# Softmax sums spread in single precision by four 32-column strips, and two projections that change places in the accumulation banks

## The chip, the cores and the metric

The kernel runs on 1 core of a Trainium2 chip. The metric is the device time of one execution in microseconds (us). Three executions of the kernel before took 1384.79, 1388.55 and 1388.83 us, median 1388.55 us. Engines are called by the profile's names: PE (TensorE; PEld are its weight loads), DVE (VectorE), ACT (ScalarE), POOL (GpSimd) and SP (SyncE, which issues the DMAs here).

## The reference

```python
# attention: x is (4, 1024, 128), 16 heads of 64
q, k, v = (split_heads(x @ w) for w in (w_q, w_k, w_v))
attn = softmax(einsum('bnqd,bnkd->bnqk', q, k) * 64 ** -0.5, axis=-1)
o = einsum('bnqk,bnkd->bnqd', attn, v)           # heads joined: (4, 1024, 1024)
y = o @ w_proj + b_proj + x
y = layernorm(y, eps=1e-6) * ln_gamma + ln_beta
x1 = layernorm(x + y)
# feed-forward, hidden size 384, weights are integers / 127
h = silu(x1 @ w_gate.T) * (x1 @ w_up.T)
out = layernorm(x1 + h @ w_down.T)
```

## The kernel before

The attention is done for 32 pairs of heads: 4 batches of 1024 tokens by 8 pairs, two heads of 64 filling the 128 partitions. The loop over pairs, `pair(p, behind, last)`, is written out once for each engine, and the engines meet only in semaphores. In round p of that loop PE does this for the pairs p, n = p+1, q = p-1 and r = p-2:

- the head of a round: the projections of K and Q of pair n (`project`, L730; f16 in a high and a low part, six matmuls each), the output projection of pair r (`project_o`, L836, single precision), and the projection of V of pair n (L737);
- 16 steps. A step makes one tile of scores of pair n, of which only the row maxima are kept (`max_tiles`, L777, reduced by DVE at L997), and one tile of scores of pair p (`score`, L797 and L802) for both heads. ACT takes the exponential of it (L581) into a ring of 8 slots, `probs`;
- behind step 8 and step 15 eight steps of the product with V (`weigh`, L817, single precision). Each head has 64 columns of PE's array and its own partitions of the result;
- behind the first eight of these, the spread of the softmax sums of pair q (`spread_sum`, L828).

The sums: POOL adds the exponentials over the 8 key tiles into `prob_sum` (L468), 14 additions a round. This leaves sums over keys still divided over 128 partitions. Before the change ACT copies each half of it to f16 (`split_sum`, L597), DVE makes the f16 rest (L1019), and PE multiplies both parts by a 128 x 64 matrix of ones (L828), so that the total of each query stands in 64 partitions of a bank. ACT copies these (L603), SP takes one row of each head to 128 partitions by DMA (L363), DVE inverts them (L1014), and SP sends the inverse to memory and back to all partitions (L371, L376). DVE multiplies the result of `weigh` by it (`norm_o`, L1028); two rounds later than the scores PE projects it and DVE adds it to `y_tok` (`add_y`, L1033).

The accumulation memory has 8 banks of 512 columns. Banks 0 to 3 are a ring of two slots of 1024 columns; its users in order are K, O (the output projection), V, and S0 to S15 with SPREAD between S8 and S9. Each user waits for who read the slot before. Banks 4 to 7 carry the maxima tiles in turn: bank 4 is also the result of `weigh`, banks 5 and 6 (`side`) take the projection of Q, and banks 4 and 5 together are called `late`.

The order of an engine's instructions is the order of the code, and nothing else sets it. In the last round (pair 31) DVE takes over one head of POOL's additions. Then come the groups of the feed-forward part, with the sums and the output projection of the last pair between them.

## Time and profile before

| | |
|---|---|
| median of the runs | 1388.55 us (1384.79 to 1388.83) |
| the profiled execution: its time / its span | 1387.39 us / 1385.5 us |
| PE busy, all L817 | 455.2 us in 2048 records |
| the four groups L797 (three) and L802, and L777 | 194 to 197 us each |
| POOL L468, additions | 1119.8 us in 448 instructions |
| DVE L997, maxima | 589.0 us in 512 |
| DVE L1019, f16 rest of the sums | 125.9 us in 64, 1968 ns each |
| ACT L597, f16 copy of the sums | 66.9 us in 64, 1047 ns each |
| ACT L603, copy of the spread sums | 32.7 us in 32, 1022 ns each |
| PE L828, spread | 33.9 us in 256 records |

A matmul in single precision stands in the trace as two records, an f16 one as one. A record's length contains the way through the array, and the next matmul begins before it ends, so PE's cost is read from start to start. The loop over pairs runs from about 58 us to 1280 us of the span. What follows is the feed-forward part.

### The profile page before, as it was taken

The page shows a single profiled execution, that of the slowest core. Times are in us where ns is not written, and L with a number is a line of the kernel's source. Part 1 is how long each engine was busy: PE and PEld are TensorE (multiplying, and loading weights), DVE is VectorE, ACT ScalarE, POOL GpSimd, SP SyncE. Part 2 cuts the span into 40 slices and gives each one's busy share as a digit, 9 for nine tenths or more (in the row PEclk, how much of TensorE's full clock was granted, in tenths as well). Part 3 has the DMA queues.
Part 4 walks back from the last instruction along what each step waited for, and adds up shares of the span by engine and source line. Part 5 has one row for each costly group of instructions (what it writes and reads, how often), then busy time and mean ns, then how long its engine had stood idle before and what let it go on. Part 6 is the DMA issues. An engine that isn't in the chain of part 4 may idle for free.

```text
span 1385.5 us, 23701 instructions
## 1 busy us (share of the span) xinstructions
PE 1322.4 (95%) x9481; PEld 574.9 (41%) x9481; DVE 1030.1 (74%) x1048; ACT 816.1 (59%) x911; POOL 1200.8 (87%) x566
## 2 busy tenths in 40 slices
PE   3799999999999999999999999999999999998786
PEld 2234434444444443444444444344444444432454
DVE  5767777777787777777778777777777877776774
ACT  3355566665566556666556655666655665556344
POOL 6299999999999999999999999999999999999563
PEclk9799999999999999999999999999999999999899
DMA  4000000000000000010000000010000000000011
GB/s 150 7 9 24 24 24 24 14 28 24 24 24 24 25 24 24 24 32 10 24 24 24 24 25 24 24 40 17 10 25 24 24 24 24 19 19 17 2 39 38
DMA packets 44013, 35.79 MB, mean 26 GB/s; under 512 B 21377, under 2 KB 38913, under 8 KB 43905
## 3 DMA queue, kind: packets, MB, share of 16 engines
q1 hardware_dynamic: 42096, 31.93, 8.2%
q10 hardware_dynamic: 1808, 2.36, 0.5%
q8 instruction: 75, 1.23, 0.4%
q14 instruction: 34, 0.27, 0.1%
HBM read 23.33 MB, written 2.36 MB: 19 GB/s over the span
## 4 chain that ended last, share of the span: by engine, by line
PE 79%; DVE 9%; POOL 6%; ACT 4%; issue 1%; DMA 1%; POOLq 0%; ACTq 0%; DVEq 0%; SPq 0%
PE ps L817 30%; PE ps L797 23%; PE ps L802 8%; PE ps L777 7%; PE ps L730 6%; POOL prob_sum L468 4%; DVE q_lo L986 3%; DVE y_tok L1033 3%; ACT q_hi L546 2%; PE ps L828 2%; DVE tile_max L997 1%; POOL rstd L490 1%; PE ps L920 1%; PE ps L929 1%; ACT x_split L656 1%
## 5 line engine op out<-in xcount | busy, mean ns | idle before, releaser
L468 POOL TENSOR_TENSOR prob_sum<-prob_sum,probs 128x1024 f32<-128x1024 f32 (+1 forms) x384 | 971.0, 2529 | 55.0 <-POOL prob_sum L468 0.5
L997 DVE TENSOR_REDUCE tile_max<-ps 128x2 f32<-128x1024 f32 x512 | 589.0, 1215 | 197.0 <-PE ps L777 193.3
L581 ACT ACTIVATE probs<-ps 128x1024 f32<-128x1024 f32 x512 | 523.5, 1024 | 52.8 <-PE ps L802 23.3
L817 PE MATMUL ps<-probs,v_slot 128*64 128x512 f32 x2048 | 455.2, 595 | 0.0
L817 PEld LDWEIGHTS ps<-probs,v_slot 128*64 128x64 f32 x2048 | 153.9, 137 | 263.0 <-issue 244.0
L777 PE MATMUL ps<-k_hi,q_hi 64*128 64x512 f16 x1024 | 197.1, 382 | 12.1 <-DVE tile_max L997 11.8
L468 POOL TENSOR_TENSOR prob_sum<-probs 128x1024 f32<-128x1024 f32 (+1 forms) x64 | 148.8, 2326 | 65.7 <-ACT probs L581 65.7
L588 ACT ACTIVATE o_raw<-ps 128x512 f32<-128x512 f32 x64 | 38.2, 598 | 280.1 <-PE ps L817 280.1
L797 PE MATMUL ps<-q_hi,k_hi 64*128 64x512 f16 x1024 | 194.8, 377 | 4.4 <-DVE y_tok L1033 1.3
L797 PE MATMUL ps<-q_hi,k_lo 64*128 64x512 f16 x1024 | 194.2, 376 | 0.0
L797 PE MATMUL ps<-q_lo,k_hi 64*128 64x512 f16 x1024 | 194.2, 376 | 0.0
L802 PE MATMUL ps<-m_tile,ones 64*128 64x512 f16 x1024 | 194.2, 376 | 0.0
L1019 DVE TENSOR_TENSOR sum_split<-prob_sum,sum_split 128x1024 f16<-128x1024 f32 x64 | 125.9, 1968 | 37.8 <-ACT sum_split L597 37.7
L797 PEld LDWEIGHTS ps<-q_hi,k_hi 64*128 64x128 f16 x1024 | 49.2, 93 | 145.2 <-ACT probs L581 122.0
L1028 DVE TENSOR_TENSOR o_norm<-o_raw,row_inv 128x1024 f32<-128x1024 f32 x32 | 104.3, 3260 | 0.8 <-DMA row_inv<-inv_dram 0.8
L730 PE MATMUL ps<-x_slot,w_slot 128*128 128x512 f16 x372 | 87.2, 385 | 0.3 <-ACT wd_t L621 0.3
L777 PEld LDWEIGHTS ps<-k_hi,q_hi 64*128 64x128 f16 x1024 | 49.5, 94 | 89.2 <-DVE tile_max L997 24.1
L992 DVE SCALAR_TENSOR_TENSOR k_lo<-ps,k_hi 128x1024 f16<-128x1024 f32 x32 | 39.2, 1225 | 56.0 <-ACT k_hi L552 56.0
L802 PEld LDWEIGHTS ps<-m_tile,ones 64*128 64x128 f16 x1024 | 49.8, 94 | 60.7
L797 PEld LDWEIGHTS ps<-q_lo,k_hi 64*128 64x128 f16 x1024 | 49.8, 94 | 60.6
L558 ACT ACTIVATE v_slot<-ps 128x1024 f32<-128x1024 f32 x32 | 32.7, 1023 | 66.8 <-PE ps L737 66.8
L836 PE MATMUL ps<-wp_slot,o_norm 128*128 128x128 f32 x512 | 64.3, 280 | 5.2 <-DVE o_norm L1028 3.2
(93 smaller groups left out, 948.8 us busy)
## 6 DMA issues: line engine op xcount, KB each, us to landing
row_inv<-inv_dram SPq DMA_DIRECT2D x64, 256.0 KB, 3.7
w_slot<-w_split SPq DMA_DIRECT2D x31, 192.0 KB, 2.2
x_tok<-in_L_attn_x_dram SPq DMA_DIRECT2D x4, 512.0 KB, 13.3
x_slot<-x_split SPq DMA_DIRECT2D x4, 512.0 KB, 3.0
wp_slot<-in_L_attn_w_proj_dram SPq DMA_DIRECT2D x32, 64.0 KB, 2.0
out_dram<-x_split SPq DMA_DIRECT2D x8, 256.0 KB, 2.3
m_tile<-max_rows SPq DMA_DIRECT2D x64, 2.0 KB
sum_t<-row_sum SPq DMA_DIRECT2D x64, 4.0 KB, 2.0
```

What stands on the lines that cost most here:

```text
L468: pool.tensor_tensor(tot, a, probs[:, kt, heads, :], ALU.add).then_inc(summed, 1)
L581: act.activation(probs[:, step % KT, :, :], ring_of(f"S{step}").rearrange("p (h n) -> p h n", h=2), ACT.Exp).then_inc(exped, 1)
L730: mm = pe.matmul(dst[:, c * 512:(c + 1) * 512], w[:, wp, :], x_hl[:, xp, c * 512:(c + 1) * 512], start=t == 0, stop=t == 2)
L777: mm = pe.matmul(couple_of(m)[:, h * 512:(h + 1) * 512], q_hi[n.parity][ROWS[h], qt * 128:(qt + 1) * 128], k_hi[n.parity][ROWS[h], half * ...
L797: pe.matmul(dst[:, h * 512:(h + 1) * 512], k[s][ROWS[h], keys], q[s][ROWS[h], queries], start=t == 0, stop=False)
L802: mm = pe.matmul(dst[:, h * 512:(h + 1) * 512], ones[ROWS[h], :], m_tile[s][ROWS[h], queries], start=False, stop=True)
L817: mm = pe.matmul(o_ps[ROWS[h], :], v_slot[p.parity][:, kt, ROWS[h]], probs[:, kt, h, :], start=kt == 0, stop=kt == KT - 1)
L836: mm = pe.matmul(dst[:, t * D:(t + 1) * D], o_norm[:, t * 128:(t + 1) * 128], wp_slot[q.parity][:, :], start=True, stop=True)
L986: dve.scalar_tensor_tensor(out=q_lo[n.parity][:, :], in0=side, scalar=Q_SCALE, in1=q_hi[n.parity][:, :], op0=ALU.mult, op1=ALU.subtract).t ...
L997: dve.tensor_reduce(tile_max[:, m // 2::KT, m % 2], couple_of(m).rearrange("p (h n) -> p h n", h=2), AX_X, ALU.max).then_inc(row_max, 1)
L1019: dve.tensor_tensor(sum_split[:, 1, c, :, :], prob_sum[q.parity][:, c, :, :], sum_split[:, 0, c, :, :], ALU.subtract).then_inc(sum_low, 1)
L1028: dve.tensor_tensor(o_norm[:, :], o_raw[r.parity][:, :], row_inv[:, :], ALU.mult).then_inc(o_normed, 1)
```

## The change

- `spread_sum` now multiplies `prob_sum` itself, in single precision, by a new 128 x 32 matrix of ones, `ones_wide`. There are four matmuls, for two halves of the queries and two heads, each with its own 32 columns of the array and its own 32 partitions of one bank (`SUM_ROWS`). `split_sum` is gone on ACT and DVE, and with it the buffer and two semaphores.
- The totals stand in 512 columns instead of 1024: ACT's copy (`keep_sum`) halves, and SP fetches them with four DMAs of 64 partitions instead of two of 128.
- The projection of Q goes to the ring's slot that O had; O goes to `late` (banks 4 and 5). The order on PE stays. The waits change with the banks: the first maxima tile waits for `q_high`, no more for `q_low`; O waits for `o_kept` and `row_max`; the second maxima tile waits for `y_added`, and S0 no more.

```diff
+SUM_ROWS = ((slice(0, 32), slice(32, 64)), (slice(64, 96), slice(96, 128)))
...
-        RING_USERS = ["K", "O", "V", "S0", "S1", "S2", "S3", "S4", "S5", "S6", "S7", "S8", "SPREAD", "S9", "S10", "S11",
+        RING_USERS = ["K", "Q", "V", "S0", "S1", "S2", "S3", "S4", "S5", "S6", "S7", "S8", "SPREAD", "S9", "S10", "S11",
...
-                for h in range(2):
-                    sp.dma_start(sum_t[:, h, :], row_sum[64 * h:64 * h + 1, :].rearrange("a (p t) -> a p t", p=128))\
-                      .then_inc(sum_t_here, 16)
+                for c in range(2):
+                    for h in range(2):
+                        row = SUM_ROWS[c][h].start
+                        sp.dma_start(sum_t[ROWS[c], h, :], row_sum[row:row + 1, :].rearrange("a (p t) -> a p t", p=64))\
+                          .then_inc(sum_t_here, 16)
...
+            pool.memset(ones_wide[:, :], 1.0).then_inc(consts, 1)
...
                         if kt == 1 and behind == 2:
-                            pool.wait_ge(sum_low, p.times(2, -2))
+                            pool.wait_ge(sum_spread, p.times(1, -1))
...
-                act.activation(row_sum[:, :], src, ACT.Copy).then_inc(sum_kept, 1)
+                act.activation(row_sum[:, :], src[:, 0:GROUP], ACT.Copy).then_inc(sum_kept, 1)
...
-                    if step == 7 and behind:
-                        split_sum(q, 1)
-                    if step == STEPS - 1 and not last:
-                        split_sum(p, 0)
...
-                elif before == "O":
-                    pe.wait_ge(y_added, r.times(1, 1))
+                elif before == "Q":
+                    pe.wait_ge(q_low, n.times(1, 1))
...
                 if m == 0 and not first:
-                    pe.wait_ge(q_low, n.times(1, 1))
+                    pe.wait_ge(q_high, n.times(1, 1))
...
+                if m == 1 and not first and n.number >= 3:
+                    pe.wait_ge(y_added, n.times(1, -2))
...
+                if kt == 0 and c == 0 and last:
+                    pe.wait_ge(y_added, p.times(1, -1))
...
-                pe.wait_ge(sum_high, q.times(2, 2))
-                pe.wait_ge(sum_low, q.times(2, 2))
+                pe.wait_ge(summed, q.times(2 * ADDS, 2 * ADDS))
...
                 for c in range(2):
-                    for part in (1, 0):
-                        for h in range(2):
-                            mm = pe.matmul(dst[ROWS[h], c * 512:(c + 1) * 512], ones[:, 0:64],
-                                           sum_split[:, part, c, h, :], start=part == 1, stop=part == 0)
+                    for h in range(2):
+                        mm = pe.matmul(dst[SUM_ROWS[c][h], 0:GROUP], ones_wide[:, :], prob_sum[q.parity][:, c, h, :],
+                                       start=True, stop=True)
...
                 if behind == 2:
-                    ring_free(p, "O", absent)
-                    project_o(r, ring_of("O"))
+                    pe.wait_ge(o_kept, p.times(2))
+                    pe.wait_ge(row_max, n.times(MAXJ))
+                    project_o(r, late)
```

PE, the head of a round, before (L730 are K and then Q, L836 is O, L737 V, L777 the maxima tile, L797 and L802 the scores):

```order
L730 MATMUL ps<-x_slot,w_slot 128x512 [waits row_max]
L730 MATMUL ps<-x_slot,w_slot 128x512 x5
L836 MATMUL ps<-wp_slot,o_norm 128x128 [waits wp_here1,o_normed,exped]
L836 MATMUL ps<-wp_slot,o_norm 128x128 x7
L737 MATMUL ps<-w_slot,x_slot 128x128 [waits k_low]
L737 MATMUL ps<-w_slot,x_slot 128x128 x23
L777 MATMUL ps<-k_hi,q_hi 128x512 [waits m_rows,k_high,q_low]
L777 MATMUL ps<-k_hi,q_hi 128x512
L797 MATMUL ps<-q_hi,k_hi 128x512 [waits k_low,q_low,y_added]
```

The same place after (L716 is Q, L823 O, L723 V, L762 the maxima tile, L782 and L787 the scores):

```order
L716 MATMUL ps<-x_slot,w_slot 128x512 [waits exped]
L716 MATMUL ps<-x_slot,w_slot 128x512 x5
L823 MATMUL ps<-wp_slot,o_norm 128x128 [waits o_normed,wp_here1,row_max,o_kept]
L823 MATMUL ps<-wp_slot,o_norm 128x128 x7
L723 MATMUL ps<-w_slot,x_slot 128x128 [waits k_low]
L723 MATMUL ps<-w_slot,x_slot 128x128 x23
L762 MATMUL ps<-k_hi,q_hi 128x512 [waits m_rows,k_high,q_high]
L762 MATMUL ps<-k_hi,q_hi 128x512
L782 MATMUL ps<-q_hi,k_hi 128x512 [waits k_low,q_low]
L782 MATMUL ps<-q_hi,k_hi 128x512
L782 MATMUL ps<-q_hi,k_lo 128x512 x2
L787 MATMUL ps<-m_tile,ones 128x512 [waits m_here1]
L787 MATMUL ps<-m_tile,ones 128x512
L762 MATMUL ps<-k_hi,q_hi 128x512 [waits y_added,o_kept]
```

No matmul changed its place here. The wait for `y_added` moved from the first score (L797) to the second maxima tile, eight matmuls later.

DVE, from the maxima of a round to the next round's K, before:

```order
L1033 TENSOR_TENSOR y_tok<-ps,y_tok 128x1024 [waits projected]
L997 TENSOR_REDUCE tile_max<-ps 128x2 [waits max_scores] x9
L1019 TENSOR_TENSOR sum_split<-prob_sum,sum_split 128x1024 [waits sum_high]
L997 TENSOR_REDUCE tile_max<-ps 128x2 [waits max_scores] x4
L1014 RECIPROCAL inv_t<-sum_t 128x16 [waits inv_in_dram,sum_t_here]
L997 TENSOR_REDUCE tile_max<-ps 128x2 [waits max_scores] x3
L1007 TENSOR_REDUCE max<-tile_max 128x16 [waits m_turned,row_max]
L1019 TENSOR_TENSOR sum_split<-prob_sum,sum_split 128x1024 [waits sum_high]
L1028 TENSOR_TENSOR o_norm<-o_raw,row_inv 128x1024 [waits projected,o_kept,inv_here]
```

And after:

```order
L1016 TENSOR_TENSOR y_tok<-ps,y_tok 128x1024 [waits projected]
L986 TENSOR_REDUCE tile_max<-ps 128x2 [waits max_scores] x13
L1003 RECIPROCAL inv_t<-sum_t 128x16 [waits inv_in_dram,sum_t_here]
L986 TENSOR_REDUCE tile_max<-ps 128x2 [waits max_scores] x3
L996 TENSOR_REDUCE max<-tile_max 128x16 [waits m_turned,row_max]
L1011 TENSOR_TENSOR o_norm<-o_raw,row_inv 128x1024 [waits projected,o_kept,inv_here]
```

Two of DVE's instructions are gone in each round; the others keep their order. The reciprocal still stands behind the thirteenth maximum.

## Rows read from the trace of the kernel before

**Rows 1.** The page, busy time of each engine, share of the span.

```profile
PE 1322.4 (95%) x9481; PEld 574.9 (41%) x9481; DVE 1030.1 (74%) x1048; ACT 816.1 (59%) x911; POOL 1200.8 (87%) x566
```

**Rows 2.** Chain of waits, 600 to 642 us: start, length, what.

```profile
630.19 1.03 ACT q_hi L546
...
631.24 1.22 DVE q_lo L986
632.47 1.14 DVE y_tok L1033
```

**Rows 3.** Waits, whole span: us in total, times, longest.

```profile
PEld ps L797 <- DVE y_tok L1033: 11.8, 30, 1.5
```

**Rows 4.** Timeline of PE, head of a round: start, length, what.

```profile
633.21 0.39 PE L777 MATMUL ps<-k_hi,q_hi 64*128 64x512 f16 x2
633.65 0.39 PE L797 MATMUL ps<-q_hi,k_hi 64*128 64x512 f16 x2
...
634.53 0.38 PE L777 MATMUL ps<-k_hi,q_hi 64*128 64x512 f16 x2
```

**Rows 5.** Timeline of PE around the spread.

```profile
604.46 0.38 PE L802 MATMUL ps<-m_tile,ones 64*128 64x512 f16 x2
604.77 7.09 PE L817 MATMUL ps<-probs,v_slot 128*64 128x512 f32 x32
611.69 1.03 PE L828 MATMUL ps<-sum_split,ones 128*64 128x512 f16 x8
612.65 0.39 PE L777 MATMUL ps<-k_hi,q_hi 64*128 64x512 f16 x2
```

**Rows 6.** Timeline of PE, feed-forward: single precision over all 128 columns.

```profile
1319.08 1.02 PE L920 MATMUL ps<-k_hi,wg_t 128*128 128x512 f32 x2
1319.94 1.02 PE L920 MATMUL ps<-k_hi,wu_t 128*128 128x512 f32 x2
```

**Rows 7.** Timeline of DVE, one round.

```profile
617.62 0.24 DVE L1014 RECIPROCAL inv_t<-sum_t 128x16 f32<-128x16 f32 x1
...
625.08 3.37 DVE L1028 TENSOR_TENSOR o_norm<-o_raw,row_inv 128x1024 f32<-128x1024 f32 x1
...
633.64 10.46 DVE L997 TENSOR_REDUCE tile_max<-ps 128x2 f32<-128x1024 f32 x9
```

**Rows 8.** Timeline of ACT, one round.

```profile
611.90 0.60 ACT L588 ACTIVATE o_raw<-ps 128x512 f32<-128x512 f32 x1 [4.93 <-PE ps L817]
612.76 1.02 ACT L603 ACTIVATE row_sum<-ps 128x1024 f32<-128x1024 f32 x1 [0.26 <-PE ps L828]
...
633.31 1.02 ACT L558 ACTIVATE v_slot<-ps 128x1024 f32<-128x1024 f32 x1 [2.10 <-PE ps L737]
```

**Rows 9.** Timeline of SP, then the tile sum_t: issue and landing.

```profile
613.81 1.15 SPq L363 DMA_DIRECT2D sum_t<-row_sum  x2
...
DMA to landing us min/median/max: 1.9/2.0/3.1
```

**Rows 10.** Timeline of POOL, an addition after idle time.

```profile
636.91 2.35 POOL L468 TENSOR_TENSOR prob_sum<-probs 128x1024 f32<-128x1024 f32 x1 [1.27 <-ACT probs L581]
```

**Rows 11.** Chain of waits, the last two rounds.

```profile
1213.11 1.03 ACT probs L581
...
1221.71 3.33 POOL prob_sum L468
...
1239.97 3.17 POOL prob_sum L468
...
1259.13 2.08 POOL prob_sum L468
...
1265.86 1.27 POOL prob_sum L468
```

**Rows 12.** Feed-forward: timelines of DVE and PE at the last pair's sums.

```profile
1310.72 2.83 DVE L1019 TENSOR_TENSOR sum_split<-prob_sum,sum_split 128x1024 f16<-128x1024 f32 x2
...
1313.70 1.91 PE L828 MATMUL ps<-sum_split,ones 128*64 128x512 f16 x8 [2.06 <-DVE sum_split L1019]
```

More of the change, by code:

```diff
@@ L588, in keep_o @@
                 act.activation(o_raw[q.parity][:, c * GROUP:(c + 1) * GROUP], o_ps, ACT.Copy).then_inc(o_kept, 1)
-            def split_sum(q, c, last=False):
-                act.wait_ge(summed, q.times(2 * ADDS, (c + 1) * ADDS))
-                if last:
-                    act.wait_ge(summed_late, (c + 1) * ADDS)
-                if not q.begin:
-                    act.wait_ge(sum_spread, q.times(1))
-                act.activation(sum_split[:, 0, c, :, :], prob_sum[q.parity][:, c, :, :], ACT.Copy).then_inc(sum_high, 1)
             def keep_sum(q, src, first):
@@ L609, in _ @@
             split_w(2)
-            keep_q(start)
+            keep_q(start, side)
             split_x(1)
@@ L872, in _ @@
             pe.wait_ge(padded, 3)
-            pe.wait_ge(consts, 1)
+            pe.wait_ge(consts, 2)
             def pair(p, behind, last):
                 n, q, r = p.step(1), p.step(-1), p.step(-2)
-                absent = (("K", "V") if last else ()) + (() if behind else ("SPREAD",)) + (() if behind == 2 else ("O",))
+                absent = (("K", "Q", "V") if last else ()) + (() if behind else ("SPREAD",))
                 if not last:
@@ L938, in group @@
                     pe.wait_ge(h_ready, g.times(HB))
-                    spread_sum(end, late)
+                    spread_sum(end, late, True)
                 if g.number == 4:
@@ L981, in split_x, with part_q @@
                 dve.tensor_tensor(x_split[:, b, 1, :], x_ps[b], x_split[:, b, 0, :], ALU.subtract).then_inc(x_low, 1)
[L983 removed]
+            def part_q(n, src):
                 dve.wait_ge(q_high, n.times(1, 1))
[L986 removed]
+                dve.scalar_tensor_tensor(out=q_lo[n.parity][:, :], in0=src, scalar=Q_SCALE, in1=q_hi[n.parity][:, :],
                                          op0=ALU.mult, op1=ALU.subtract).then_inc(q_low, 1)
@@ L1039, in _ @@
             split_w(2)
-            part_q(start)
+            part_q(start, side)
             split_x(1)
@@ L1053, in pair @@
                 part_k(n, ring_of("K"))
-                part_q(n)
+                part_q(n, ring_of("Q"))
                 if behind == 2:
-                    add_y(r, ring_of("O"))
+                    add_y(r, late)
                 for m in range(MAXJ):
                     max_tiles(n, m)
-                    if m == 8 and behind:
-                        split_sum(q, 1)
                     if m == 12 and behind:
```

47 lines of the change are left out of this document (15 added, 32 removed).

## The prediction

> **What bounds the kernel now.** I read the busy times first [rows 1]: PE is busy for 95% of the span and POOL for 87%; DVE (74%) and ACT (59%) have room. Then the chain of waits inside the loop over pairs: in a round of 38.5 us it lies on PE except for one stretch at the round's head, where it goes over ACT's q_hi, DVE's q_lo and DVE's addition to y_tok [rows 2]. So I read PE's timeline there. The first maxima tile starts at 633.21 and the first score at 633.65, 0.44 us later; further on, one such group follows another in 0.22 us (four of them lie between 633.65 and 634.53) [rows 4]. The extra 0.22 us is the wait of the first score for y_tok, and the list of waits has it 30 times [rows 3], once in each round with an output projection. Everything else that ACT and DVE do in a round is beside PE's work. At the end it is different: from the second exponential of round 30 (1213.1 us) the chain is on POOL's additions, through all of rounds 30 and 31 [rows 11]. What moves PE in rounds 30 and 31 counts for nothing there, what moves POOL counts in full. So: PE decides until 1213 us, POOL to about 1278 us, and in the feed-forward part the engines wait on each other in turn.
>
> **The head of the round.** The order of the matmuls is the same, only the waits change. The first score no longer waits for y_tok. It waits for q_low; q_lo ends with the start of the y_tok addition at 632.47 [rows 2], long before 633.4, where the score can now stand. What is late next? The second maxima tile waits for y_tok (ends at 633.6) and would start at 634.53 - 0.22 = 634.31: free. The second score waits for V, which ACT has at 633.31 + 1.02 = 634.33 [rows 8], and would start at 634.53: free. The maxima tiles wait for DVE, which needs 10.46 / 9 = 1.16 us each, with the first from 633.64 [rows 7], while PE comes every 5 x 0.216 = 1.08 us. The ninth tile would be asked for at 634.31 + 7 x 1.08 = 641.9 and needs seven maxima done, 633.64 + 7 x 1.16 = 641.8. That is free by 0.1 us or less, the thinnest margin in the sum. The output projection now waits for both halves of o_raw of round p-1; the last of them is copied in 0.60 us [rows 8] from the end of the weighing, and K and Q (2.7 us) stand between. So I take the whole 0.22 us. Rounds 2 to 30 are 29: -6.4 us. The bounds are 0 and -6.4; nothing in this edit can cost more than the old wait did, since y_tok itself comes no later.
>
> **The spread.** Before: eight f16 matmuls, from 611.69 to the next group at 612.65, 0.96 us [rows 5]. They run two at a time, one per half of the array's columns: 4 x 0.216 = 0.86, and 0.10 us for the change to row halves. After: four matmuls in single precision. One of them over all 128 columns takes 1319.94 - 1319.08 = 0.86 us [rows 6]. The weighing in two column halves needs 6.92 us (604.77 to 611.69) for 16 such matmuls [rows 5], 0.43 each, so two halves run at once at the full rate of each. For four strips there is no row. Bounds: 0.86 us if all four run together, 1.72 if two do, 3.43 if one does. I take 0.86, since two streams lose nothing against one, and since each half goes on with its own next matmul without waiting for the other, by the same rows. To this comes a change of the array's division that was not there before: the weighing uses column halves, so did the spread, and the new spread uses quarters. A change of division is visible at 604.46 to 604.77: 0.31 us where 0.22 is the step, so 0.09 us [rows 5]. New spread: 0.09 + 0.86 + 0.10 = 1.05, against 0.96: +0.09 us. It counts in rounds 1 to 29, 29 times: +2.6 us.
>
> The Trainium skill ("TensorEngine Tiling (Array Packing)", Key Properties) says that a change of the tiling mode drains the engine. The trace agrees, with the 0.09 us above; without a drain between halves and quarters the sum would be 2.6 us lower.
>
> **The split sums.** ACT loses two copies of 1.05 us and DVE two of 1.97 us in each round. Up to 1213 us PE's work covers both, so this is worth nothing there: the PE rows show no wait for them. POOL adds faster while DVE is quiet, but POOL already waits 1.27 us in every round for the second exponential [rows 10]; its gain becomes idle time. From 1213 us it counts. An undisturbed addition takes 2.35 us [rows 10]. In round 30 the one beside the first split takes 3.33 us, and beside the second split and o_norm two take 3.17 us or a little less, of which I give one to the split [rows 11]: 0.98 + 0.82. In round 31 a half-size addition takes 2.08 us against 1.27 [rows 11]: 0.81. Sum -2.6 us. The bounds are 0 (POOL then waits for exponentials) and -3.4 (both stretched additions go). I expect no wait: PE's last round starts its first score earlier by the whole y_tok wait there, 1.3 to 1.5 us [rows 3], so the exponentials come earlier too.
>
> **Feed-forward.** The last pair's sums are split by DVE in 2.83 us, and PE waits 2.06 us for them [rows 12], with POOL's and DVE's next norm behind the same stretch. The additions themselves ended with round 31, so that wait goes. The bounds are 0 and -2.8; I take -2.1. The spread costs 1.91 us there, as the engine's clock had fallen; the new one costs about as much.
>
> **The sums' way to the inverse.** ACT's copy shrinks from 1.02 to 0.60 us, as o_raw of the same size shows [rows 8], and ends at 613.36. SP then issues four DMAs in place of two, at 1.15 / 2 = 0.575 us each [rows 9]. The last starts at 613.4 + 3 x 0.575 = 615.1 and lands 2.0 us later, at 617.1. DVE asks for it at 617.62 [rows 7]: 0.5 us to spare, cost nothing. Behind the reciprocal stand the last three maxima, and PE's tiles behind these. SP's next DMAs (inverse, maxima rows) begin after 617.8, so nothing queues.
>
> **Sum.** -6.4 + 2.6 - 2.6 - 2.1 = -8.5 us on the profiled execution's 1387.39 us (its span is 1385.5): 1378.9. The median of the runs is 1.2 us above the profiled one, so I forecast 1380.
>
> **Rivals.**
> - The strips do not run four at a time. For it: no row shows four streams, and each takes four bytes per element from all 128 partitions. Against it: two such streams run at full rate [rows 5, 6]. Two at a time cost 0.86 us more in each of 29 rounds, 24.9 us: 1405. One at a time costs 2.57 x 29 = 74.5 us: 1454. This is the case that ends slower. It decides from 0.38 us more per spread on, where 29 x 0.38 = 11 us eat the gain and the noise bound.
> - The strips run together but not at four times the rate. A spread at 1.12 us would cost 0.26 x 29 = 7.5 us more: 1387.5. The Trainium skill ("TensorE: Matmul & The Clock Gate", Measured speedup vs the span model) has 3.07 times for four packed tiles, and 3.43 / 3.07 = 1.12. No row here shows four tiles; the rows for two show a full factor of two, which speaks against it.
> - The gain at the head goes to another wait: DVE's maxima, with a margin under 0.1 us, or V. Then 6.4 us are missing: 1386.4. For it: DVE's 1.16 us against PE's 1.08. Against it: after the first nine tiles DVE catches up during the weighing, so nothing is carried over from round to round.
> - The fourth DMA is late. Landings of up to 3.1 us occur [rows 9]; that would be 0.6 us past DVE's request, of which the last maxima tile can take 0.1. 0.5 x 29 = 14.5 us: 1394.5. Against it: the median is 2.0 us and each DMA is half as large.
>
> **Chances.** Forecast 0.70; strips two or one at a time 0.12; less than fourfold 0.06; gain lost at the head 0.06; late DMA 0.06. Forecast's own range is 1375 to 1385 (drain or not, bounds of the end). Range: 1374 to 1391, which takes in the second and third rival and leaves out about 0.18. This kernel's measurement can tell 0.3%, 4.2 us, from no change: below 1384.4 is faster. Of the forecast 0.03 lies above that. Faster 0.67, within 0.3% 0.15, slower 0.18.
>
> **What would show it.** PE's timeline: first maxima tile to first score 0.22 us instead of 0.44, and no wait for y_tok in the list. End of the weighing to the maxima tile behind the spread: about 1.05 us, with the records of the four strips starting within some tens of ns of each other; starts 0.43 us apart, strip after strip, would be the first rival. A round of 38.35 us. DVE's reciprocal without idle time before it. POOL's idle time per round above 1.27 us, and its two stretched additions of round 30 shorter. In the feed-forward part no wait of PE before the spread. The prediction is wrong if the round is longer than 38.5 us, or if the gain at the end is under 3 us.

## The result, and the profile after

The changed kernel takes 1380.88 us, median of 5 runs (1378.44 to 1381.71); the kernel before, in 5 runs beside and ahead of it, 1386.47 us (1384.79 to 1388.83). The ratio is 0.9946 with a 95% interval of 0.993 to 0.9963: faster by 5.6 us by the medians. The profiled execution of after has 1378.44 us and a span of 1376.6 us, 8.9 us under the span of before.

Busy times of after, from the page:

```profile
PE 1320.7 (96%) x9481; PEld 563.9 (41%) x9481; DVE 868.5 (63%) x984; ACT 742.0 (54%) x847; POOL 1144.1 (83%) x567
```

Against [rows 1]: DVE lost 162 us, ACT 74 and POOL 57, PE 1.7. The span lost 8.9. Nearly all the work that was taken away had stood beside PE. The span's 8.9 us is more than the medians' 5.6: the profiled execution of after is the fastest of its five, that of before lies 0.9 us above its median. To see where the 8.9 us are, I cut the span at the same marks in each kernel. "Start" goes from PE's first matmul to the first maxima tile of round 0, "loop" from there to that tile in round 30 (30 rounds), "POOL" from the first addition of round 30 to the start of the last of the two rstd operations in round 31, "feed-forward" from there to the end of the span. "Round" is a round with nothing unusual, "long rounds" are those that took over 0.1 us more. All in us:

| kernel | start | loop | round | long rounds | POOL | feed-forward |
|---|---|---|---|---|---|---|
| before | 48.74 | 1152.73 | 38.486 | none | 63.23 | 108.0 |
| after | 47.17 | 1152.25 | 38.386 | 39.49, 38.59, 39.26 | 60.62 | 104.0 |
| e1: new banks, old sums | 49.41 | 1146.46 | 38.253 | 38.52 | 63.05 | 109.1 |
| e2: old banks, new sums | 48.59 | 1157.79 | 38.619 | 39.00, 39.31, 38.79 | 60.49 | 103.8 |
| e3: two halves, 64 columns of ones | 50.03 | 1170.89 | 39.104 | none | 62.12 | 104.0 |
| e4: one DMA for the sums | 48.60 | 1150.00 | 38.384 | none | 60.67 | 104.6 |
| e6: DVE busy again | 46.02 | 1152.20 | 38.392 | 38.61, 39.36, 38.60, 38.99 | 63.09 | 104.8 |
| e8: wait at the end again | 49.74 | 1152.20 | 38.383 | 38.58, 39.20, 38.90, 39.02 | 60.64 | 108.9 |
| e9: e4 and a quiet start | 44.51 | 1149.97 | 38.383 | none | 60.63 | 104.5 |
| e5: reciprocal after all maxima | 45.01 | 1163.15 | 38.39 | seven, 40.23 to 40.28 | 64.89 | 104.1 |

From before to after: start -1.6, loop -0.5, head of round 30 another -0.2, POOL -2.6, feed-forward -4.0: -8.9 us. The loop's -0.5 is a small difference of larger numbers: 28 heads at -0.233, 29 spreads at +0.132, three long rounds at +2.2 together.

PE's timeline of after, the end of a weighing, the spread, and the next round's head (start, length, what):

```profile
603.30 7.09 PE L804 MATMUL ps<-probs,v_slot 128*64 128x512 f32 x32
610.32 1.06 PE L815 MATMUL ps<-prob_sum,ones_wide 128*32 128x512 f32 x8
611.32 0.39 PE L762 MATMUL ps<-k_hi,q_hi 64*128 64x512 f16 x2
...
631.87 0.39 PE L762 MATMUL ps<-k_hi,q_hi 64*128 64x512 f16 x2
632.09 0.38 PE L782 MATMUL ps<-q_hi,k_hi 64*128 64x512 f16 x2
```

Head: 631.87 to 632.09 is 0.22 us, against 0.44 in [rows 4]. Spread: 610.32 to 611.32 is 1.00 us, against 0.96 in [rows 5]; the weighing ahead of it takes 7.02 from start to start, against 6.92. With three digits: head 0.448 to 0.226, weighing 6.917 to 7.017, spread 0.966 to 0.998.

How many of the spread's eight records are open in short windows, same kernel (stretch, its length, PE busy and in brackets the records that run in it, granted clock, DMA share, GB/s):

```profile
610.30:610.37 0.07, 0.05 (x4) 0.05 (x8) 1.00 0.00 0
610.37:610.75 0.38, 0.38 (x4) 0.11 (x8) 1.00 0.00 0
610.75:610.80 0.05, 0.05 (x8) 0.00 (x0) 1.00 0.00 0
```

Four records, one per strip, start within the first 0.07 us. Nothing starts for the next 0.38 us, and then the second pass of all four starts within 0.05 us (the two columns in these lines are matmuls and weight loads). So the four strips run at once.

The issues of SP behind the spread, and POOL's first addition of a round, from the timelines of these two engines in after (in brackets: idle time ahead, and what ended it):

```profile
612.08 2.45 SPq L364 DMA_DIRECT2D sum_t<-row_sum  x4
...
635.34 2.35 POOL L470 TENSOR_TENSOR prob_sum<-probs 128x1024 f32<-128x1024 f32 x1 [2.62 <-ACT probs L583]
```

SP needs 2.45 us for the four issues, where [rows 9] have 1.15 for two. POOL idles 2.62 us ahead of the round's first addition, where [rows 10] have 1.27: what it gains by DVE's quiet is idle time there, as forecast.

The chain of waits of after, last two rounds and the last pair's sums (start, length, what), answering to [rows 11] and [rows 12]:

```profile
1212.00 2.36 POOL prob_sum L470
...
1219.49 2.38 POOL prob_sum L470
...
1236.82 2.37 POOL prob_sum L470
1239.32 3.15 POOL prob_sum L470
...
1256.82 1.28 POOL prob_sum L470
...
1306.48 0.99 PE ps L815 x8
1307.48 2.88 PE ps L918 x24
```

One of [rows 11]'s additions of 3.33 us and one of 3.17 us have become 2.37 us, the one at 1239.32 beside o_norm has stayed, and the 2.08 us of round 31 are 1.28. In the feed-forward part PE's spread follows on the work before it; the wait of 2.06 us in [rows 12] is gone. And the spread takes 1.00 us from start to start, not 1.84 (1313.70 to 1315.54 in before). Why is told with e8.

### The profile page after: what moved, and what is told of

Same layout as the page of the kernel before. It is cut to its first block, busy times and chain, and to the rows that moved or that the text cites. A ratio compares the mean times of both kernels' runs of the same rounds, so it can differ in the third digit from the quotient of the medians.

```text
span 1376.6 us, 23636 instructions
## 1 busy us (share of the span) xinstructions
PE 1320.7 (96%) x9481; PEld 563.9 (41%) x9481; DVE 868.5 (63%) x984; ACT 742.0 (54%) x847; POOL 1144.1 (83%) x567
## 4 chain that ended last, share of the span: by engine, by line
PE 86%; POOL 6%; DVE 4%; ACT 2%; DMA 1%; issue 1%; SPq 0%; POOLq 0%; ACTq 0%; DVEq 0%
PE ps L804 31%; PE ps L782 22%; PE ps L762 8%; PE ps L787 7%; PE ps L716 6%; PE ps L823 4%; POOL prob_sum L470 3%; PE ps L723 3%; PE ps L815 2%; DVE tile_max L986 1%; PE ps L909 1%; POOL rstd L492 1%; ACT x_split L645 1%; PE ps L918 1%; DMA x_tok<-in_L_attn_x_dram 1%
## 5 line engine op out<-in xcount | busy, mean ns | idle before, releaser
L470 POOL TENSOR_TENSOR prob_sum<-prob_sum,probs 128x1024 f32<-128x1024 f32 (+1 forms) x384 | 916.5, 2387 | 56.1 <-POOL prob_sum L470 2.2
L762 PE MATMUL ps<-k_hi,q_hi 64*128 64x512 f16 x1024 | 197.1, 382 | 13.7 <-DVE tile_max L986 13.4
L782 PE MATMUL ps<-q_hi,k_hi 64*128 64x512 f16 x1024 | 194.5, 377 | 1.5 <-ACT probs L583 1.5
L782 PE MATMUL ps<-q_hi,k_lo 64*128 64x512 f16 x1024 | 194.2, 376 | 0.0
L782 PE MATMUL ps<-q_lo,k_hi 64*128 64x512 f16 x1024 | 194.2, 376 | 0.0
L787 PE MATMUL ps<-m_tile,ones 64*128 64x512 f16 x1024 | 194.2, 376 | 0.0
L1011 DVE TENSOR_TENSOR o_norm<-o_raw,row_inv 128x1024 f32<-128x1024 f32 x32 | 71.0, 2220 | 84.3 <-DMA row_inv<-inv_dram 84.3
L782 PEld LDWEIGHTS ps<-q_hi,k_hi 64*128 64x128 f16 x1024 | 49.3, 93 | 130.9 <-ACT probs L583 119.4
L762 PEld LDWEIGHTS ps<-k_hi,q_hi 64*128 64x128 f16 x1024 | 49.5, 94 | 106.7 <-DVE tile_max L986 32.3
L716 PE MATMUL ps<-x_slot,w_slot 128*128 128x512 f16 x372 | 87.3, 385 | 0.3 <-ACT wd_t L614 0.3
L787 PEld LDWEIGHTS ps<-m_tile,ones 64*128 64x128 f16 x1024 | 49.8, 94 | 60.7
L782 PEld LDWEIGHTS ps<-q_lo,k_hi 64*128 64x128 f16 x1024 | 49.8, 94 | 60.6
L823 PE MATMUL ps<-wp_slot,o_norm 128*128 128x128 f32 x512 | 63.7, 278 | 4.8 <-DVE o_norm L1011 3.2
L823 PEld LDWEIGHTS ps<-wp_slot,o_norm 128*128 128x128 f32 x512 | 63.0, 194 | 10.9 <-DVE o_norm L1011 3.5
## 6 DMA issues: line engine op xcount, KB each, us to landing
x_tok<-in_L_attn_x_dram SPq DMA_DIRECT2D x4, 512.0 KB, 13.3
```

The lines of the kernel that those rows point to most:

```text
L470: pool.tensor_tensor(tot, a, probs[:, kt, heads, :], ALU.add).then_inc(summed, 1)
L716: mm = pe.matmul(dst[:, c * 512:(c + 1) * 512], w[:, wp, :], x_hl[:, xp, c * 512:(c + 1) * 512], start=t == 0, stop=t == 2)
L762: mm = pe.matmul(couple_of(m)[:, h * 512:(h + 1) * 512], q_hi[n.parity][ROWS[h], qt * 128:(qt + 1) * 128], k_hi[n.parity][ROWS[h], half * ...
L782: pe.matmul(dst[:, h * 512:(h + 1) * 512], k[s][ROWS[h], keys], q[s][ROWS[h], queries], start=t == 0, stop=False)
L787: mm = pe.matmul(dst[:, h * 512:(h + 1) * 512], ones[ROWS[h], :], m_tile[s][ROWS[h], queries], start=False, stop=True)
L823: mm = pe.matmul(dst[:, t * D:(t + 1) * D], o_norm[:, t * 128:(t + 1) * 128], wp_slot[q.parity][:, :], start=True, stop=True)
```

## The experiments

Each theory named in the expectations is one of the prediction's terms or rivals. A ratio is always against the kernel before, run beside it: its median is 1388.13 us beside e1 to e4 and 1386.29 us beside e5 to e9. The table and the rows come from one traced execution of each kernel.

**e1_swap: the new banks without the new sums.**

```diff
-RING_USERS = ["K", "O", "V", "S0", ...
+RING_USERS = ["K", "Q", "V", "S0", ...
 # Q is projected into the ring and read there by keep_q and part_q;
 # project_o and add_y use the bank "late", behind o_kept 2p and row_max
 # first score waits for q_low (the ring), second maxima tile for y_added
```

> The kernel before with the change of banks alone: Q in the ring, the output projection in banks 4 and 5; the f16 split of the sums and its spread stay. My account: the first score follows the first maxima tile in 0.22 us instead of 0.45, so a round takes 38.26 us instead of 38.49, 29 rounds give 6.5 us, and nothing is gained at the end; about 1380 us where before is 1386.5. Rival 1 (the head's gain needs DVE and ACT to be free of the splits): a round stays at 38.49 or falls by less than 0.1 us, 1384 to 1387. Rival 2 (the gain of the whole change sits in the last rounds and the feed-forward part): as rival 1.

Measured: 1381.09 us, ratio 0.9953 (0.9936 to 0.997). PE's timeline at a round's head:

```profile
631.72 0.39 PE L776 MATMUL ps<-k_hi,q_hi 64*128 64x512 f16 x2
631.95 0.38 PE L796 MATMUL ps<-q_hi,k_hi 64*128 64x512 f16 x2
```

The round is 38.253 us against 38.486: -0.233, of which the head, 0.448 to 0.226, is -0.222. The loop is 6.3 us shorter, POOL's stretch (63.05) and the feed-forward part are not. The head's term is right, and nothing else takes its place.

**e2_sums: the new sums with the old banks.** It is the change without the lines of e1.

```diff
-RING_USERS = ["K", "Q", "V", "S0", ...
+RING_USERS = ["K", "O", "V", "S0", ...
```

> The changed kernel with the banks as before: O in the ring, Q in banks 5 and 6; only the sums are spread in single precision by four strips. My account: the round costs 0.13 us more than before (38.62), +3.8 us over 29 rounds; the last two rounds' additions on POOL give 2.6 us back and the feed-forward part 2 to 4; some rounds lose up to 1 us to late DMAs of the sums. Together 0 to -3 us against before, 1383.5 to 1386.5. Rival (the strips themselves shorten the round, since DVE and ACT are freed): a round under 38.49 and 1380 or less.

Measured: 1385.62 us, ratio 0.9986 (0.9971 to 1.0001). The round is 38.619 us, +0.133; weighing 7.017, spread 0.999, head 0.449. Three rounds are longer still, POOL's stretch is 60.49 and the feed-forward part 103.8. So the sums alone lose in the loop (+5.1 us) what they give at the end (-2.7 and -4.2). The two halves add up: -0.233 + 0.133 = -0.100, and after's round is 0.100 shorter than before's. The product of the two ratios is 0.9939, after's is 0.9946.

**e3_halves: single precision in two column halves, over 64 columns of ones.** It tells whether the four strips gain by running together, or would have been fast anyway.

```diff
-ones_wide = sb("ones_wide", [128, 32], F32)
+ones_wide = sb("ones_wide", [128, 64], F32)
 for c in range(2):
     for h in range(2):
-        mm = pe.matmul(dst[SUM_ROWS[c][h], 0:GROUP], ones_wide[:, :], prob_sum[q.parity][:, c, h, :],
+        mm = pe.matmul(dst[ROWS[h], c * 512:(c + 1) * 512], ones_wide[:, :], prob_sum[q.parity][:, c, h, :],
                        start=True, stop=True)
 # row_sum 128x1024 again, two DMAs to sum_t
```

> The changed kernel, its four single-precision matmuls of the sums with 64 columns of ones in the two halves of the array in place of 32 columns in four strips; the totals then stand in 1024 columns and come by two DMAs as before. If the four strips run all at once, halves run two at a time and need 1.72 us plus 0.10 to the next group, 1.82 against 1.10 in the changed kernel: +0.72 us a round, 39.1 us, about +20 us. If the strips gain nothing over halves, the round stays near 38.4 and the time within 3 us of the changed kernel. Without a change of the array's division between weighing and spread its first record should follow the weighing without the 0.10 us gap.

Measured: 1401.23 us, ratio 1.0097 (1.0074 to 1.0121). PE's timeline, then windows over the same spread:

```profile
614.24 7.09 PE L802 MATMUL ps<-probs,v_slot 128*64 128x512 f32 x32
621.16 1.89 PE L813 MATMUL ps<-prob_sum,ones_wide 128*64 128x512 f32 x8
622.98 0.39 PE L760 MATMUL ps<-k_hi,q_hi 64*128 64x512 f16 x2
```

```profile
621.10:621.25 0.15, 0.09 (x2) 1.00 0.00 0
621.25:621.57 0.32, 0.32 (x2) 1.00 0.00 0
621.57:621.65 0.08, 0.08 (x4) 1.00 0.00 0
621.65:622.00 0.35, 0.35 (x4) 1.00 0.00 0
```

Two records start at a time, 0.43 us apart (a record is some 0.6 us long, so two pairs overlap in a window). The spread is 1.819 us: 4 x 0.43, and 0.10 for the change to row halves. The weighing ahead of it is 6.917 us again, as before. So the 0.100 us in after's 7.017 are the change from column halves to quarters, and go when there is none. The round is 39.104 us, 0.718 more than after's; 29 times that is 20.8 us, and 0.0151 x 1386 = 20.9 us is what the ratios differ by. The strips do pay for themselves, and the first rival has its price here: this is what two at a time costs.

**e4_one_dma: the four DMAs of the sums made one.** The strips are ordered head by head, so that one DMA takes the four rows to 128 partitions.

```diff
-SUM_ROWS = ((slice(0, 32), slice(32, 64)), (slice(64, 96), slice(96, 128)))
+SUM_ROWS = ((slice(0, 32), slice(64, 96)), (slice(32, 64), slice(96, 128)))
-for c in range(2):
-    for h in range(2):
-        row = SUM_ROWS[c][h].start
-        sp.dma_start(sum_t[ROWS[c], h, :], row_sum[row:row + 1, :].rearrange("a (p t) -> a p t", p=64))
+sp.dma_start(sum_t[:, :, :].rearrange("p h t -> p (h t)"),
+             row_sum[0:97:32, :].rearrange("a (p t) -> a p t", p=32))
```

> The changed kernel with the sums fetched by one DMA of four rows to 128 partitions instead of four DMAs. SP is then done 1.8 us earlier. My account: the three rounds of the changed kernel's trace that are 0.2 to 1.1 us longer, in which DVE waits for sum_t, go away; every round is 38.39 us and the time falls by about 2 us against the changed kernel. Rival (those rounds have another cause, or one large DMA lands as late): two or three longer rounds remain, and the time is the same.

Measured: 1378.15 us, ratio 0.9936 (0.9914 to 0.9958). The interval overlaps after's, so the times alone don't tell them apart; the traces do. What e4 removes is this, DVE's timeline of after in one of its three long rounds:

```profile
418.51 4.62 DVE L986 TENSOR_REDUCE tile_max<-ps 128x2 f32<-128x1024 f32 x4 [7.56 <-PE ps L762]
424.26 0.26 DVE L1003 RECIPROCAL inv_t<-sum_t 128x16 f32<-128x16 f32 x1 [1.14 <-DMA sum_t<-row_sum]
```

and PE's, right behind:

```profile
425.65 0.39 PE L762 MATMUL ps<-k_hi,q_hi 64*128 64x512 f16 x2 [0.93 <-DVE tile_max L986]
```

A late landing holds DVE's reciprocal for 1.14 us, its next maxima come late, and PE waits 0.93 us for a bank. That is the prediction's fourth rival, in 3 rounds of 29. The kernels with four DMAs of the sums and the reciprocal behind maxima tile 12 (after, e2, e6, e8) have 3, 3, 4 and 4 long rounds. Of those with one or two DMAs, before, e3, e4 and e9 have none. e1 has one of 38.52 us, round 13, and that too is a late landing: DVE waits 0.30 us for sum_t there.

The long rounds do not fall at random. They are 9, 13 and 24 in after, and 2, 9, 13 and 24 in both e6 and e8. The DMA view of after from the first issue of the sums to their last landing, in round 9 (418.8 to 424.2, the long one above):

```profile
q1 hardware_dynamic: 320, 0.01, 2.9%
q8 instruction: 1, 0.02, 1.6%
q14 instruction: 1, 0.01, 0.5%
```

In round 10 (458.3 to 462.0) the same view has the first of these kinds alone. In round 9 a packet of 16 KB and one of 8 KB, of the kind that the view calls instruction, run beside the sums' own. Eight of the traces have the landings (those of e4 and e9 have not): 256 such stretches. In 50 the last landing is more than 0.1 us later than the kernel's median, and all 50 have an instruction packet in them; of the 170 without one none is late. In 36 such a packet ran and the landing was on time. So a late landing goes with these packets, which come in the same rounds of kernels with much the same code. That they delay it is the plain reading; no run moved them.

In e4 SP's issue is short:

```profile
612.15 0.60 SPq L361 DMA_DIRECT2D sum_t<-row_sum  x1
```

0.60 us, against 2.45 for the four. The loop is 1150.00 us, 2.25 less than after's, which is the three rounds' excess.

**e6_dve_busy: dummy subtractions on DVE where the split was.** They write a tile that nothing reads, so DVE is as busy as before and everything else is as in after. It tells whether POOL's term at the end comes from DVE's quiet.

```diff
 for m in range(MAXJ):
     max_tiles(n, m)
+    if m == 8 and behind:
+        dve.tensor_tensor(scrap[:, :], x_tok[:, 0:S], scrap_in[:, :], ALU.subtract)
 join_max(n)
+dve.tensor_tensor(scrap[:, :], x_tok[:, 0:S], scrap_in[:, :], ALU.subtract)
 # and one in the last round, after its sixth addition
```

> The changed kernel with DVE made as busy as before: at the two places of a round where it made the f16 rest of the sums, and once in round 31, it subtracts two 1024-column tiles that nobody needs, with no wait. My account of the end: POOL's additions are stretched again beside these, 0.98 and 0.8 us in round 30 and 0.8 us in round 31, so the span from POOL's first addition of round 30 to its square root of round 31 (60.6 us in the changed kernel, 63.2 before) returns to about 63; the rounds stay at 38.39 us, since PE covers POOL there. Time +2 to +3 us against the changed kernel. Rival (the end gained because the first score of round 31 comes earlier): the span stays at 60.6 and the time is the same.

Measured: 1384.03 us, ratio 0.9977 (0.9962 to 0.9992). POOL's timeline in round 30 of e6, and then of after:

```profile
1213.17 15.63 POOL L473 TENSOR_TENSOR prob_sum<-prob_sum,probs 128x1024 f32<-128x1024 f32 x6
...
1231.25 16.67 POOL L473 TENSOR_TENSOR prob_sum<-prob_sum,probs 128x1024 f32<-128x1024 f32 x6
```

```profile
1214.49 14.87 POOL L470 TENSOR_TENSOR prob_sum<-prob_sum,probs 128x1024 f32<-128x1024 f32 x6
...
1231.82 15.64 POOL L470 TENSOR_TENSOR prob_sum<-prob_sum,probs 128x1024 f32<-128x1024 f32 x6
```

The same six additions take 0.76 and 1.03 us longer, each set with one subtraction of DVE beside it. POOL's stretch is 63.09 us, as long as before's 63.23; after's is 60.62. The loop (1152.20) does not notice: there POOL idles ahead of its first addition. So the term of 2.6 us is DVE's quiet. The rival, by which it comes from the earlier first score of round 31, is out by e1 too: that score is early there, and POOL's stretch is 63.05. By the ratios e6 is 4.3 us slower than after (their intervals just touch), more than this term; the feed-forward part, 0.8 us longer, is another piece of it, and the rest is not located.

**e8_end_wait: the halves made again at the end.** ACT and DVE make the last pair's two f16 halves into a tile that nothing reads, and PE's spread waits for them. Spread and everything in the loop are as in after.

```diff
 # act, then dve, at g.number == 1:
+act.activation(scrap[:, 0, c, :, :], prob_sum[end.parity][:, c, :, :], ACT.Copy).then_inc(scrap_high, 1)
+dve.tensor_tensor(scrap[:, 1, c, :, :], prob_sum[end.parity][:, c, :, :], scrap[:, 0, c, :, :],
+                  ALU.subtract).then_inc(scrap_low, 1)
 # pe, spread_sum
 if late_too:
+    pe.wait_ge(scrap_low, 2)
```

> The changed kernel, in whose feed-forward part ACT and DVE make the f16 halves of the last sums again, for nobody, and PE's spread waits for them as before. The feed-forward part (from that square root to the end) took 108.1 us before and 104.0 in the changed kernel. If all 4.1 us hang on that wait (2.1 us of waiting, then the spread at half the clock and its echo in the norms), it returns to 107.5 to 108. If only the wait itself counts, it stands at 106. The rest of the kernel is as in the changed one: +2 or +4 us.

Measured: 1382.62 us, ratio 0.998 (0.9964 to 0.9995). The feed-forward part is 108.9 us against 104.0: all that the change gave there is gone again, and more than the wait. PE's timeline in e8, then windows of PE there (stretch, length, PE busy, weight loads busy, DVE, ACT, POOL, granted clock, DMA share, GB/s):

```profile
1312.31 1.06 PE L825 MATMUL ps<-prob_sum,ones_wide 128*32 128x512 f32 x8 [2.17 <-DVE scrap L1171]
1313.31 4.57 PE L928 MATMUL ps<-wd_t,w_split 128*128 128x128 f32 x24
```

```profile
1312.30:1313.30 1.00, 0.99 (x8) 0.17 (x8) 0.85 (x8) 0.00 (x0) 0.86 (x2) 1.00 0.00 0
1313.30:1315.50 2.20, 2.20 (x14) 2.20 (x11) 1.19 (x9) 1.98 (x5) 2.11 (x6) 0.51 0.00 0
1315.50:1317.80 2.30, 2.30 (x17) 2.30 (x16) 1.72 (x5) 1.96 (x6) 0.73 (x2) 0.72 0.03 4
```

The same view at the same place, of PE alone in before:

```profile
1313.70:1315.60 1.90, 1.90 (x9) 0.51 0.00 0
1315.60:1318.00 2.40, 2.40 (x16) 0.68 0.00 0
```

and of after, with all engines:

```profile
1307.40:1310.40 3.00, 3.00 (x29) 2.98 (x26) 1.69 (x13) 2.50 (x6) 2.69 (x7) 1.00 0.00 0
```

After PE has idled for 2.17 us (2.06 in before), its granted clock falls to the level of 1.2 GHz once work has begun again, and is 0.51 in the first of these stretches. The next one is at 0.72 (0.68 in before), part of it still at the low level: in all the clock is low from 1313.4 to 1316.8 in e8 and from 1313.7 to 1317.1 in before. In before this falls on the spread (1.84 us from start to start where after has 1.00) and on the work behind it (3.54 us where after has 2.78); in e8 on the work behind it alone (4.40). e1, which has the wait, has the low clock behind it as well (1310.2 to 1313.7). In the seven kernels without the wait the clock is 1.00 at this place. So in before the wait cost 2.06 + 0.84 + 0.76 = 3.7 us.

The 4.0 us between the two traces have one more piece, which is not the change's. Early in the feed-forward part the clock is low in every kernel, but not for as long; PE alone, in before and then in after:

```profile
1283.10:1289.80 6.70, 3.91 (x17) 0.50 0.00 0
```

```profile
1281.90:1285.20 3.30, 3.30 (x14) 0.50 0.00 0
```

The output projection there takes 3.6 us in before and 2.95 in after. It takes 3.6 us in e4, e8 and e9 too, which do the same as after there. So 0.6 us of the 4.0 lie in where this low stretch fell in two executions, and after's feed-forward part is at the short end of its kind: 103.8 to 104.8 us without the wait, 108.0 to 109.1 with it.

**e9_quiet_start: e4, with POOL's first additions held back.** The start column of the table differs by up to 5.5 us between kernels that do the same there, and nothing in the change explains it. The traces suggest a reason: DVE splits two weights while POOL adds its first tiles, and whoever starts first delays the other. Where POOL was first (before, e1, e2, e3, e4, e8) DVE's two splits take 5.9 to 6.6 us together and the start is 48.59 us or more; where DVE was first (after, e5, e6) they take 4.50 and the start is 45.01 to 47.17.

```diff
 # pool, ahead of its first addition (and the edits of e4)
 pool.wait_ge(vec_loaded, 48)
+pool.wait_ge(w_low, 3)
```

> The version with one DMA for the sums, in which POOL's first addition to y_tok also waits until DVE has made the low parts of all three weights. In four of five traces POOL's addition began just before DVE's second and third of these, which then took 5.9 to 6.6 us together, and 4.50 us in the one trace in which DVE was first. My account: DVE takes under 3 us for the two, PE's first maxima tile of round 0 (47.2 to 50.0 us behind PE's first instruction so far) comes at 46.5 or earlier in every run, and the time falls by 1 to 3 us against the version with one DMA, 1375 to 1377. Rival (POOL's additions are then late themselves, or PE waits for something else there): no change, 1378.

Measured: 1375.59 us, ratio 0.992 (0.9901 to 0.9939), the fastest kernel here. The interval still touches those of after and e4, so the gain over them is not shown by the times. In the profiled execution the start is 44.51 us, the shortest of all, but e5 has 45.01 without this edit; what it does in the other runs no trace shows. DVE's two splits, timeline of before:

```profile
13.20 2.75 DVE L974 SCALAR_TENSOR_TENSOR w_split<-probs,w_split 128x1024 f16<-128x1024 f32 x1
```

of after:

```profile
13.27 1.22 DVE L963 SCALAR_TENSOR_TENSOR w_split<-probs,w_split 128x1024 f16<-128x1024 f32 x1
...
14.40 3.37 DVE L963 SCALAR_TENSOR_TENSOR w_split<-probs,w_split 128x1024 f16<-128x1024 f32 x1
```

of e9:

```profile
13.42 2.35 DVE L962 SCALAR_TENSOR_TENSOR w_split<-probs,w_split 128x1024 f16<-128x1024 f32 x2
```

and POOL's of after, beside DVE's two rows above:

```profile
13.38 3.30 POOL L444 TENSOR_TENSOR y_tok<-x_tok,b_all 128x1024 f32<-128x1024 f32 x1 [10.95 <-DMA beta_all<-in_L_attn_ln_beta_dram]
16.83 3.14 POOL L449 TENSOR_TENSOR x_tok<-x_tok,beta_all 128x1024 f32<-128x1024 f32 x1
```

Read in turns, these rows fit to 0.1 us: DVE runs 13.27 to 14.49; POOL, issued at 13.38, gets its 2.35 us only behind it and ends at 16.68; DVE's second, issued at 14.40, gets its 1.2 us behind that and ends at 17.77; POOL's second runs behind that and ends at 19.97. In before POOL came first (12.53, 2.35 us), so DVE's first split was the one that waited, and the two take 6.04 us instead of 4.50. POOL's first start hangs on the landing of a DMA, 12.53 us in before and 13.38 in after, and DVE's 13.2 to 13.3 lies between. With POOL held back the two take 2.35. The Trainium skill ("SBUF — State Buffer", Who interferes with whom) says that DVE and GpSimd share a port pair under an exclusive lock, and that a DVE instruction with two inputs in SBUF contends with a GpSimd instruction that reads SBUF. The trace agrees, and by the ends just told the one that comes second waits for the whole of the other.

**e5_invert_last: the reciprocal behind all sixteen maxima.** It gives the four DMAs 3.4 us more, and tells whether o_norm, which now waits for row_inv, has as much to spare.

```diff
-if m == 12 and behind:
+if m == MAXJ - 1 and behind:
     invert(q, behind == 1)
```

> The changed kernel with its four DMAs, DVE's reciprocal moved behind all 16 maxima of the round instead of 13. DVE can then no longer hold up PE's maxima tiles when a DMA is late, so no round is longer than the others: -2 us. But the inverse leaves 3.5 us later, and o_norm (22.8 to 25.2 us of a round that ends its weighing at 26.1) moves to about 26.4 to 28.8, beside the low part of K that the score of the next round needs: 0 to 0.3 us a round, 0 to +9 us. I expect a time within 3 us of the changed kernel. If late DMAs were not the cause of the long rounds, they remain.

Measured: 1396.0 us, ratio 1.0071 (1.0045 to 1.0096). That is 17 us slower than after by the ratios, the wait for sum_t is gone as expected, and most rounds are unchanged at 38.39 us; but seven take 40.23 to 40.28. DVE's timeline, a good round and a bad one, then POOL's additions beside them, then PE in the bad one:

```profile
624.50 1.42 DVE L1011 TENSOR_TENSOR o_norm<-o_raw,row_inv 128x1024 f32<-128x1024 f32 x1 [6.27 <-DMA row_inv<-inv_dram]
...
663.45 3.35 DVE L1011 TENSOR_TENSOR o_norm<-o_raw,row_inv 128x1024 f32<-128x1024 f32 x1 [6.84 <-DMA row_inv<-inv_dram]
```

```profile
624.98 3.15 POOL L470 TENSOR_TENSOR prob_sum<-prob_sum,probs 128x1024 f32<-128x1024 f32 x1
...
663.37 2.35 POOL L470 TENSOR_TENSOR prob_sum<-prob_sum,probs 128x1024 f32<-128x1024 f32 x1
```

```profile
667.05 2.02 PE L823 MATMUL ps<-wp_slot,o_norm 128*128 128x128 f32 x16 [1.61 <-DVE o_norm L1011]
```

In the good round o_norm starts 0.48 us ahead of POOL's addition, takes 1.42 us, and the addition stretches. In the bad one row_inv has landed 0.55 us later behind the reciprocal (7.14 us against 6.59), o_norm starts 0.08 us behind POOL's addition, takes 3.35 us, and PE waits. So half a microsecond of a DMA becomes 2.5 us by the order of two starts. In between there are all values: o_norm takes roughly what is left of the addition that it meets, and 1.2 us of its own. In the seven bad rounds it starts 0.08 to 0.76 us behind an addition, in all the others of the loop 1.4 us or more, or while POOL idles. My expectation of at most 3 us in all was wrong by this step: I had counted how late row_inv lands, not what o_norm takes when it starts just behind an addition. Seven such rounds explain 13 us of the loop. The loop is 10.9 us longer than after's, since after's three long rounds are missing here (2.2 us). The same happens once more in round 30 (3.30 us, 0.12 behind an addition), and POOL's stretch is 64.89 us, 4.3 longer. The profiled execution is the fastest of four (1391.41 us), so the 17 us of the ratios were not all traced.

## Why the prediction was right, and where a term was not

The forecast was 1380.0 us, the median is 1380.88. That they are so close is in part luck: the forecast took 8.5 us from a median of 1388.55, and the median beside after is 1386.47. The fall is 5.6 us by the medians, 7.5 by the ratio and 8.9 by the two traces. Two terms of the sum hold as they were, two were sized too low, with opposite signs, and two parts were not counted, the late landings and the start; together they make the sum look better than its terms.

- **The head: right.** -6.4 forecast; 29 heads at 0.222 are -6.4. By the whole round of e1 it is -0.233, 28 of them in the loop and -0.2 in round 30: -6.7. The thin margin of 0.1 us on the ninth maxima tile held. The rival by which this gain goes to another wait is out.
- **Four strips at once: right.** The windows show four records starting together. e3 has the price of two at a time. The Trainium skill's factor of 3.07 for four packed row tiles ("TensorE: Matmul & The Clock Gate", Measured speedup vs the span model) is not what these four column strips show: four matmuls one by one would take 4 x 0.86 = 3.4 us [rows 6], the spread of four takes 0.998 us from its start to the next group's, its change of division with it, a factor of 3.4. By the starts of its two passes, 0.453 us apart where one alone needs 0.43, it would be 3.8.
- **The spread's price: sized too low.** The step "0.09 + 0.86 + 0.10 = 1.05, against 0.96: +0.09" measured 0.100 + 0.998 = 1.098, against 0.966: +0.132, 29 times +3.8 and not +2.6. The new change of division is 0.100 and not 0.09; the second pass starts 0.453 us behind the first, where I had assumed 0.43; the rest is in the step to the next group. "Two streams lose nothing against one" does not carry over to four streams exactly.
- **POOL at the end: right, term by term.** -2.6 forecast and measured. e6 puts DVE's load back and gets 63.09 us of before's 63.23.
- **Feed-forward: half.** -2.1 forecast, -4.0 between the two traces, 3.4 to 3.7 of it the change's. The wait went as said. The failed step is the sentence "the spread costs 1.91 us there, as the engine's clock had fallen; the new one costs about as much". The clock had fallen because of the very wait that I was removing. With it went 0.84 us of the spread and 0.76 us of the matmuls behind it. e8 puts the wait back and the low clock comes with it. [rows 12] showed the wait and the slow spread side by side, and I took them for two facts.
- **The sums' way to the inverse: the late DMA did occur.** "0.5 us to spare, cost nothing" is right for 26 of 29 rounds (the median round has 0.6). In three, DVE waits for sum_t, 1.1 us at the longest, and the rounds are 2.2 us longer in all. I had taken an issue of 0.575 us and the median landing. The issues of after are 0.596 us at the median and landings go up to 3.6 us. The rival priced this at all 29 rounds; right would have been to price only those in which an instruction packet runs beside the sums, as the rows under e4 show. The other kernels with four DMAs and the reciprocal at the same place have 3 or 4 such rounds, and of those with fewer only e1 has one, of 0.27 us.
- **The start: not counted.** -1.6 us of the profiled difference come from ahead of the loop, where nothing was changed. DVE's two splits, 6.04 us in before and 4.50 in after, account for 1.54 of it: a race of two starts on DVE and POOL. It is part of why the two profiled executions say 8.9 us and the medians 5.6.
- **A slip in a rival.** The strips were said to end the kernel slower from 0.38 us more per spread on, 11 us in all. By the prediction's own numbers it takes the gain of 8.5 and the bound of 4.2, 12.7 us, so 0.44 us per spread. Nothing hangs on it: the spread came out 0.05 us above its forecast.

My sum of -8.5 met the span's -8.9 as: head -6.7 (for -6.4), spread +3.8 (for +2.6), late DMAs +2.2 (for 0), POOL -2.6 (for -2.6), feed-forward -4.0 (for -2.1), start -1.6 (for 0).

Of what was to show it: the four starts together, 0.22 us at the head, no wait for y_tok and POOL's longer idle time (2.2 us or more in each round, where 1.27 was) are all there. The round is 38.386 us where 38.35 was forecast, by the spread's 0.04. DVE's reciprocal without idle time holds in 26 rounds.

What stays open: in e8 the feed-forward part is 4.9 us longer than after's; wait and low clock behind it account for 3.8 and the early low stretch for 0.6, the last 0.5 was not followed. POOL's stretch of e3, 62.12 us, is 1.5 us longer than after's, and no run tells why. That the spread of the runs' times within one kernel (1376.36 to 1383.03 for e1) is the race at the start fits the table, but only one execution of each kernel has a trace, so it is not shown.

## What to carry to other kernels

When you count the end of one of PE's waits, look at the granted clock behind it: if it is low there, as behind the 2.06 us here, the work that follows gets faster too. When DVE and POOL both read two tensors from SBUF, don't price their contention by an average: it is a question of which of the two starts first, and moving a start by half a microsecond across that line can cost or save a whole instruction of the other. A transfer split into more DMAs is issued over a longer time and has less to spare when one lands late: take its cost from the slowest landing, look which other packets run in the rounds where that happens before you call it chance, and look for a layout in which one DMA does it.

## What the runs showed of the hardware that I had not expected

- Changing how TensorE's array is divided cost 0.09 to 0.10 us each time, also from column halves to column quarters (weighing 7.017 us with a quartered group behind it, 6.917 with a halved one). The Trainium skill ("TensorEngine Tiling (Array Packing)", Key Properties) says that a change of the mode drains the engine, and the trace agrees.
- Single precision in four column strips starts a pass every 0.453 us, in two halves every 0.43.
- TensorE's granted clock fell to 1.2 GHz (0.51 in the windows) for over 3 us just after an idle time of 2.06 to 2.17 us had ended, in the three kernels that have that idle time, and stayed at 1.00 there in the seven that have not.
- The sums' DMAs landed late (up to 5.4 us from the first issue, where 3.6 is the median) only in rounds in which a DMA packet of the kind instruction ran beside them: 50 of 50 late landings in eight traces.
- DVE's o_norm, one instruction of one shape, took from 1.2 to 3.4 us, and the value depends on how much of POOL's addition is left when it starts.
- One DMA of four rows to 128 partitions was issued in 0.60 us, the median of one of the four that it replaces.
